# Macaron transformer layer on eight cores: key and query projections first, value projection moved into the attention loop

### What does this kernel compute?

```python
# B=4, S=4096, D=2048, 16 heads of 128
x = x + 0.5 * ffn(layernorm(x))
h = layernorm(x)
q, k, v = split_heads(h @ Wq), split_heads(h @ Wk), split_heads(h @ Wv)
scores = einsum('bhsd,bhtd->bhst', q, k) * 128**-0.5 + mask   # mask: |block_i - block_j| <= 2
x = x + merge_heads(softmax(scores) @ v) @ Wo
x = x + 0.5 * ffn(layernorm(x))
```

### What was edited?

The keys are projected in one go, then all eight query pieces, then the first three value pieces. The other seven value pieces are emitted in the attention loop, one per item, at the place where four of the query pieces stood. The value weights now go through `wSA`, behind the keys' weights, and the query weights through `wSB`, loaded at the start of the head group. In the first head group of a chunk the layer norm's calls follow the new order of pieces. A value piece is taken out of PSUM by ScalarE, a query piece by VectorE, as before.

```diff
@@ ph_attn
         dma_w(("wk", c, hg), "A", slot_dst(wS[0], 16, 512), wpiece_cols(dwk, hg * 512))
-        dma_w(("wv", c, hg), "B", slot_dst(wS[1], 16, 512), wpiece_cols(dwv, hg * 512))
+        dma_w(("wq", c, hg), "B", slot_dst(wS[1], 16, 512), wpiece_cols(dwq, hg * 512))
...
-                        bank[:, :], XnTS(l, cc), wS[1][:, cc * 512:(cc + 1) * 512],
+                        bank[:, :], XnTS(l, cc), wS[0][:, cc * 512:(cc + 1) * 512],
...
-                                  wS[0][:, cc * 512 + h * 128: cc * 512 + (h + 1) * 128],
+                                  wS[1][:, cc * 512 + h * 128: cc * 512 + (h + 1) * 128],
...
         korder = [("k", h, ts) for ts in tsubs for h in range(4)]
-        for (kind, h, ts) in korder[:4]:
+        for (kind, h, ts) in korder:
             ln_wait(*ts)
             proj_piece("k", h, ts)
             if lnq:
                 ln(lnq.pop(0))
-        for l in range(3):
-            ln_wait(l, 1)
-            proj_piece("v", l)
-            if lnq:
-                ln(lnq.pop(0))
-        for (kind, h, ts) in korder[4:8]:
-            ln_wait(*ts)
-            proj_piece("k", h, ts)
-            if lnq:
-                ln(lnq.pop(0))
-        for l in range(3, 6):
-            ln_wait(l, 1)
-            proj_piece("v", l)
-        for (kind, h, ts) in korder[8:12]:
-            ln_wait(*ts)
-            proj_piece("k", h, ts)
-        p.wait("gpsimd", s_pm)
-        dma_w(("wq", c, hg), "A", slot_dst(wS[0], 16, 512), wpiece_cols(dwq, hg * 512))
-        for l in range(6, 10):
-            ln_wait(l, 1)
-            proj_piece("v", l)
-        p.wait("gpsimd", s_pm)
-        dma_w(("wo", c, hg), "B", slot_dst(wS[1], 4, D), wpiece_rows(dwo, hg * 512))
+        pmK = s_pm.n
+        p.wait("gpsimd", s_pm, pmK)
+        dma_w(("wv", c, hg), "A", slot_dst(wS[0], 16, 512), wpiece_cols(dwv, hg * 512))
         if ln is not None:
             ln.drain()
             p.wait("tensor", ln.sem)
         for h in range(4):
             proj_piece("q", h, (1, 4))
-        spliced = [("q", h, (5, 4)) for h in range(4)]
+            proj_piece("q", h, (5, 4))
+        vq = list(range(10))
+        for l in range(3):
+            proj_piece("v", vq.pop(0))
+        p.wait("gpsimd", s_pm)
+        dma_w(("wo", c, hg), "B", slot_dst(wS[1], 4, D), wpiece_rows(dwo, hg * 512))
         for i in range(n_it + 3):
             if i < n_it:
                 st_a(i)
-            if spliced:
-                kind, h, ts = spliced.pop(0)
-                proj_piece("q", h, ts)
+            if vq:
+                proj_piece("v", vq.pop(0))
             if 0 <= i - 1 < n_it:
                 st_b(i - 1)
```

### What does the profiler show before the change?

One profiled execution on the slowest core, in us unless ns is written; L12 is line 12 of the kernel. 1 busy time (PEld: TensorE's weight loads), 2 busy tenths in 40 slices (PEclk: granted clock), 3 DMA queues, 4 the chain that ended last, 5 costly groups with the idle time before them and its releaser, 6 DMA issues. The chain is left out here.

```text
span 3410.6 us, 34852 instructions; the slowest of 8 cores (3364.8 to 3410.6 us)
## 1 busy us (share of the span) xinstructions
PE 2413.0 (71%) x12236; PEld 1145.4 (34%) x12236; DVE 918.0 (27%) x1922; ACT 733.2 (21%) x1346; POOL 60.2 (2%) x61
## 2 busy tenths in 40 slices
PE   3595758768768787559545956587787876975667
PEld 2352324324333333224222523243343432432232
DVE  3001431420511503520332024315115033045003
ACT  4111041211211211421032211413112122124110
POOL 0000000000000000000000000000000000000000
PEclk9786969779788788779767978797897887977788
DMA  5313033033033031131463121120320413201342
GB/s 149 50 25 50 2 49 50 1 50 50 1 50 50 1 64 35 26 50 25 99 197 50 26 50 32 18 50 1 50 50 1 71 29 50 50 1 25 53 71 99
DMA packets 103130, 157.52 MB, mean 46 GB/s; under 512 B 2076, under 2 KB 92208, under 8 KB 98352
## 3 DMA queue, kind: packets, MB, share of 16 engines
q0 software_dynamic: 97296, 117.48, 21.5%
q1 hardware_dynamic: 5664, 37.81, 2.9%
HBM read 255.98 MB, written 16.78 MB: 80 GB/s over the span
## 5 line engine op out<-in xcount | busy, mean ns | idle before, releaser
L507 PE MATMUL pg<-XnT,wSA 128*128 128x512 bf16 (+1 forms) x1536 | 309.7, 366 | 106.5 <-DMA wSA<-wk 102.1
L353 PE MATMUL pg<-XnT,wSB 128*128 128x512 bf16 (+1 forms) x1280 | 279.7, 379 | 105.8 <-DMA wSB<-w 105.8
L686 PE MATMUL pg<-wSB,aoAll 128*128 128x512 bf16 x1024 | 283.5, 425 | 30.9 <-DVE Xb L693 21.2
L597 ACT ACTIVATE Praw<-pS,att 128x384 f32<-128x384 f32 x256 | 148.8, 581 | 723.6 <-DVE att L587 711.1
L353 PE MATMUL pg<-XnT,wSA 128*128 128x512 bf16 (+1 forms) x1280 | 286.4, 387 | 11.8 <-DVE XnT L270 11.8
L522 PE MATMUL pg<-wSB,XnT 128*128 128x512 bf16 x1280 | 289.0, 387 | 0.0
L536 PE MATMUL pg<-XnT,wSA 128*128 128x512 bf16 x1024 | 256.2, 413 | 15.2 <-DMA wSA<-wq 15.2
L543 DVE TENSOR_SCALAR Qb<-pg 128x512 bf16<-128x512 f32 x64 | 44.2, 691 | 827.3 <-PE pg L536 827.3
L507 PEld LDWEIGHTS pg<-XnT,wSA 128*128 128x128 bf16 x1536 | 157.2, 103 | 255.8 <-issue 142.7
L571 PE MATMUL pS<-Mk,Mq 4*128 4x384 bf16 x256 | 102.4, 400 | 175.5 <-ACT Praw L597 175.5
L366 ACT ACTIVATE h_s<-pg,b1T 128x512 bf16<-128x512 f32 (+1 forms) x160 | 103.2, 645 | 570.0 <-PE pg L353 568.7
(11 more groups left out here) (71 smaller groups left out, 1971.0 us busy)
## 6 DMA issues: line engine op xcount, KB each, us to landing
Xb<-x SPq DMA_DIRECT2D x20, 1024.0 KB, 25.5
wSA<-w POOLq DMA_DIRECT2D x8, 2048.0 KB, 14.1
wSB<-w POOLq DMA_DIRECT2D x8, 2048.0 KB, 19.4
wSA<-wk POOLq DMA_DIRECT2D x8, 2048.0 KB, 14.1
wSB<-wv POOLq DMA_DIRECT2D x8, 2048.0 KB, 23.0
wSA<-wq POOLq DMA_DIRECT2D x8, 2048.0 KB, 14.7
wSB<-wo POOLq DMA_DIRECT2D x8, 2048.0 KB, 13.3
y<-Xb SPq DMA_DIRECT2D x16, 1024.0 KB, 3.9
```

What stands on the lines that cost most here:

```text
L353: t0=t0, nt=nt: e.matmul(bank[:, 0:nt * 128], slot[:, cc * 512 + s4 * 128: cc * 512 + (s4 + 1) * 128], xnt_rhs(t0, nt, cc), start=(cc == 0 ...
L507: e.matmul(bank[:, 0:nt * 128], wS[0][:, cc * 512 + h * 128: cc * 512 + (h + 1) * 128], xnt_rhs(i0, nt, cc), start=(cc == 0), stop=(cc == ...
L597: p.op("scalar", lambda e, bank=bank, par=par, hh=hh: e.activation(Praw[par][:, hh * 384:(hh + 1) * 384], bank[:, hh * 512: hh * 512 + 384 ...
L686: e.matmul(wbank[:, :], aoAll[:, slot * 512 + h2 * 128: slot * 512 + (h2 + 1) * 128], wS[1][:, h2 * D + cg * 512: h2 * D + (cg + 1) * 512] ...
```

### What were the times without the change?

| what | value |
|---|---|
| time, 2 runs | 3417.35 and 3654.28 us, median 3535.82 us |
| the profiled execution's own time | 3412.19 us |
| its span on the slowest core (core 0) | 3410.6 us |
| spans of the 8 cores | 3364.8 to 3410.6 us |
| mean granted TensorE clock, core 0 | 0.817 of full speed |
| TensorE matmul (PE) busy | 2413.0 us, 71% |
| VectorE (DVE) busy | 918.0 us, 27% |
| ScalarE (ACT) busy | 733.2 us, 21% |
| PE idle before the keys' matmuls (L507) | 106.5 us, 102.1 of it until wk landed |
| PE idle before the queries' matmuls (L536) | 15.2 us, all until wq landed |
| PE idle before the mask matmuls of `st_a` (L571) | 175.5 us, all until an exponential (L597) ended |

### What did the forecast say?

TensorE was taken to bound the projections, the score-maximum-exponential chain the loop. Savings ahead of the loop less the loop's extra cost gave 6.5 us per head group, times eight 52 us: from 3417 to 3365 us, range 3310 to 3410.

### Faster or slower?

Change in run time: -0.79%.

| what | before | after |
|---|---|---|
| runs, median (lowest to highest) | 13 runs: 3417.35 us (3397.72 to 3654.28) | 14 runs: 3388.36 us (3366.79 to 3617.23) |
| ratio after to before | | 0.9921, 95% interval 0.989 to 0.9952 |
| the profiled execution's time | 3412.19 us | 3394.99 us |
| spans of the 8 cores | 3364.8 to 3410.6 us | 3348.2 to 3393.4 us |
| granted clock, median of the cores of die 0 and die 1 | 0.817, 0.822 | 0.830, 0.829 |

The change made the kernel 0.8% faster, about 27 us of 3417. The ratios, here and in the experiments, compare undisturbed runs only, so they can differ from that of the two medians.

What follows compares the result with a forecast made beforehand.

Steps and rivals of the forecast that it cites:

- 8.5 us per spliced item at the low clock: Attention loop: estimated length of an item carrying a value piece, 6.7 us if the clock stays up.
- Time ahead of the loop: Ahead of the loop: 10.5 us of pieces leave and the 2.26 us query-weight wait goes, 12.8 us less per head group.
- Items 1 to 3: Attention loop: value pieces replace query pieces in these items, giving 4.2 us back per head group at the low clock.
- Item 6: Attention loop: this item newly carries a value piece and takes about 4.5 us more per head group.
- Items 4 and 5: Attention loop: these items newly carry value pieces and take 8.8 us more per head group at the low clock.
- the 6.5 us: Net saving per head group, leaning low between 3.7 us and about 13 us because the idle gaps stay.
- The rival on record: Loop: slow value pieces, ScalarE copies delaying items like query copies; items 4 to 6 cost 16 us, about 3440 us; no separate chance.
- The layer norm: Two head groups: it loses its value pieces as cover, a few us left in the range.

### Why was the prediction right in its direction and too large in its size?

**The cause of the gain.** The kernel became 0.8% faster because the query pieces left the attention loop, where four of them cost about 6 us more per head group than ahead of it. In the loop, their copy out of PSUM stood on VectorE ahead of the maximum of the item before, so that copy, maximum and exponentials followed one another behind each piece while TensorE waited. With the old order kept and only this copy given to ScalarE, the kernel was 1.3% faster than before (ratio 0.9867). With the old order kept and the four query pieces put ahead of the loop, it was as fast (0.9865). Taking the copies off VectorE's place in the chain accounts for the whole gain. What the new order brought beside it went again: with all pieces ahead of the loop, the new order was 2.4 us shorter there than the old one, in which TensorE waits for the query weights (98.8 against 101.2 us per head group without layer norm); the value pieces cost 1.4 us more in the loop than ahead of it, and longer waits for the layer norm and for loads, told below, took the rest.

The chain behind a query piece in the kernel before, from its timelines of DVE and ACT (second head group, item 3; start, length, operation, idle before):

```profile
859.20 0.69 DVE L543 TENSOR_SCALAR Qb<-pg 128x512 bf16<-128x512 f32 x1 [4.53 <-PE pg L536]
859.99 0.96 DVE L587 TENSOR_REDUCE att<-pS 128x1 f32<-128x768 f32 x1
...
861.16 0.58 ACT L597 ACTIVATE Praw<-pS,att 128x384 f32<-128x384 f32 x1 [8.54 <-DVE att L587]
```

and behind a value piece in the kernel after (second head group, item 5):

```profile
839.74 0.96 DVE L587 TENSOR_REDUCE att<-pS 128x1 f32<-128x768 f32 x1
...
842.45 0.58 ACT L527 CAST Vt<-pg 128x512 bf16<-128x512 f32 x1 [4.19 <-PE pg L522]
843.12 0.58 ACT L597 ACTIVATE Praw<-pS,att 128x384 f32<-128x384 f32 x1
```

Before, VectorE stood idle for 4.53 us, waiting for the piece, though the scores that the maximum reads, those of item 2, were there: the copy is emitted first. From the copy's start to the exponential it was 1.96 us (859.20 to 861.16). After, the maximum runs beside the piece, at 839.74, and from the copy's start to the exponential it is 0.67 us. The Trainium skill, in "PSUM — Partial Sum Buffer", section "Engine vs sequencer instructions", says that the queues of ScalarE and VectorE are strict FIFO; these rows agree, with the 4.53 us of waiting ahead of a maximum that could have run.

**The clock stayed up more often as well.** In the kernel before, after a wait of 3.32 us the query piece took 5.30 us, at a granted clock of 0.68 from 853.7 to 859.0; in the kernel after, after a wait of 1.73 us a value piece took 3.62 us, at 1.00, the 2.4 GHz level. That the copy's engine decides this is shown by the kernel after with its value copies given to VectorE and nothing else changed: of the value pieces of items 4 and 5 (two items, eight head groups, eight cores), 116 of 128 had a mean granted clock over 0.95 of full speed with the copy on ScalarE, and 32 of 128 with it on VectorE, where the wait ahead of them was 3.04 to 3.40 us instead of 1.73 to 2.02 us. That the length of the wait is the link was not tested by itself. The prediction counted 8.5 us per spliced item at the low clock and 6.7 us at the high one. The means came out at 7.4, 9.0 and 8.0 us for items 1 to 3 and 7.1 to 7.2 us for items 4 and 5: in the kernel after the piece of item 1 was over 0.95 in all 64 head groups of the eight cores, that of item 2 in 15, that of item 3 in 40, those of items 4 and 5 in 57 and 59.

**What was right.** The terms of one head group without layer norm, items counted from 0. Time ahead of the loop: 12.8 us less per head group was forecast, and 12.1 us were measured in the six head groups without layer norm. Items 1 to 3: 4.2 us back forecast, 4.6 us measured. Item 6: 4.5 us more forecast, 4.3 us measured. Items 4 and 5 cost 5.4 us instead of 8.8 us. Together that is 7.0 us, against 6.5 us forecast. In part this is luck: the 6.5 us was a lean between 3.7 us at the low clock and 13 us at the high one, and items 1 to 3 came out near the low-clock estimate, items 4 and 5 at the high-clock one (2 x 2.6 = 5.2 us). The 4.2 us for items 1 to 3 also does not follow from its rows: in that head group the three items lasted 29.1 us (833.62 to 862.74), 3.6 us more than three of 8.5 us. The rival on record, that every value piece runs slow and its copy on ScalarE holds an item up as much as one on VectorE, with 3440 us, did not hold: giving the value copies to VectorE made the kernel 96 us slower than the change left it (ratio 1.0202 against 0.9921).

**What was wrong.** The forecast was 52 us from 6.5 us per head group; about 27 us came. Two terms fail.
- The layer norm was left in the range as "a few us". In the two head groups with it, the time ahead of the loop fell by only 5.8 us instead of 12.1 us, so it took back 12.6 us. The value pieces had stood between the key pieces and the layer norm's steps. The time that TensorE waits for the layer norm's steps grew by 9 us (109.7 and 4.5 us before, in the lines of the transposes and of the key matmuls, 116.5 and 6.7 us after). The key pieces there also took longer, 47.8 instead of 42.6 us per head group (mean of the eight cores), at a granted clock of 0.82 instead of 0.89; some of that comes back, since the ten value pieces among them had run slow there as well (39.0 us, against 35 us at 3.5 us each). From the lines of PE, two of the kernel before, then two of the kernel after:

```profile
L507 PE MATMUL pg<-XnT,wSA 128*128 128x512 bf16 (+1 forms) x1536 | 309.7, 366 | 106.5 <-DMA wSA<-wk 102.1 <-DVE XnT L270 4.5
L265 PE MATMUL pPT<-idb,Xn 128*128 128x128 bf16 x320 | 35.0, 277 | 109.7 <-DVE Xn L255 89.4 <-DVE XnT L270 20.2
...
L507 PE MATMUL pg<-XnT,wSA 128*128 128x512 bf16 (+1 forms) x1536 | 315.3, 372 | 129.5 <-DMA wSA<-wk 122.8 <-DVE XnT L270 6.7
...
L265 PE MATMUL pPT<-idb,Xn 128*128 128x128 bf16 x320 | 35.9, 282 | 116.5 <-DVE Xn L255 96.2 <-DVE XnT L270 20.3
```

- The sum had no term for the loads of other weights. Per core, as a mean of the eight cores of one profiled execution each, ahead of the loop the change saved 84 us (6 x 12.1 and 2 x 5.8), and items 0 to 6 gave back 41 us (8 x 5.15): 43 us remain. Of that, about 10 us went into longer waits for the key weights (6 x 1.7), 18 us into the parts of the kernel outside the attention, 16 of them between the two chunks, and about 3 us into what follows item 6. Mean spans of the profiled pair differ by 11 us accordingly (3385.4 and 3374.1). Single executions vary, and the 27 us of the runs are the better measure.

A third point is one of reading, not of size. The prediction counted the seven value pieces as a gain ahead of the loop and a smaller cost in it. With all ten value pieces of the kernel after put ahead of the loop, it took 3365.34 us, ratio 0.9871 to the kernel before: the seven cost 24.0 us there and 25.4 us in the loop. Moving them into the loop was by itself worth nothing.

**What stays open.** All three kernels with the new use of the two weight buffers (the kernel after, the one with all values ahead of the loop, the one with the value copies on VectorE) show the longer loads (736 to 743 us between the chunks, 17.6 to 18.1 us waiting for the key weights). All three with the old use (the kernel before, the one with all queries ahead, the one with the query copies on ScalarE) do not (726 to 728 us, 16.3 to 16.7 us). Why is not shown. In both kernels most of the waits for the key weights last about 16 or about 20 us; over 18 us were 6 of 48 before (eight cores, six head groups) and 25 of 48 after. One reading is that cores which load at the same moment share the bandwidth. In the kernel after, the key weights of the second head group came after a wait of 20.4 us on core 4, whose key pieces started at 723.69 us, as they did at 720 to 724 us on four more cores; and after 15.85 us on core 0, whose wait began 4.7 us earlier (698.58 against 703.25 us):

```profile
714.43 25.89 PE L507 MATMUL pg<-XnT,wSA 128*128 128x512 bf16 x106 [15.85 <-DMA wSA<-wk]
```

### What carries over to other kernels?

Where a piece of independent work is spliced into a pipelined loop, look at which engine takes its result out, and at what stands behind that copy in the same engine's order. Here the copy on VectorE held up the maximum and cost 5.6 us per head group against the same copy on ScalarE, where it stood late in the chain. Before filling a loop's idle time, measure the loop without any filling: the bare items lasted 4.1 to 4.8 us with about 1.2 us of waiting, and seven pieces of 3.5 us gained nothing there (25.4 us in the loop, 24.0 us ahead of it).

### What was not expected of the hardware?

The highest mean clock did not go with the shortest time. With all value pieces ahead of the loop, the granted clock was the lowest of the six kernels (0.811 to 0.815 on the eight cores, 0.828 to 0.832 after), and the kernel was no slower than the change (ratio 0.9871 against 0.9921). In its bare loop the clock stayed at 0.50 of full speed, the 1.2 GHz level, from 820.6 to 841.1 us (core 0, second head group), and that cost nothing that could be seen: item 4 without a piece lasted 4.1 us there at 0.50, as it did in the kernel before at a mean of 0.68 and in the one with the query copies on ScalarE at 0.82. TensorE ends each of these items waiting for an exponential. In this loop the clock counted in the items with a piece, which lasted 7.0 us at 1.00 and 10.1 us with the piece at 0.58.
